# Plain fp32 products in place of split-operand products for the gated up projection and the attention scores, with the heads laid out for row quarters

### Which function is being tuned?

```python
    # gated feed-forward, H = 1024, D = 256
    up_gate = jnp.einsum('bsd,hd->bsh', x, W1)
    up_lin = jnp.einsum('bsd,hd->bsh', x, W3)
    hidden = jax.nn.silu(up_gate) * up_lin
    hidden = fwht(hidden)
    out = jnp.einsum('bsh,dh->bsd', hidden, W2)
...
    # attention, 16 query heads, 4 key heads, head width 16
    Q = rmsnorm((x @ Wq).reshape(B, T, HQ, Dh).transpose(0, 2, 1, 3))
    V = (x @ Wv).reshape(B, T, HKV, Dh).transpose(0, 2, 1, 3)
    K = rmsnorm(V)
    Q = Q.reshape(B, HKV, g, T, Dh)
    scores = jnp.einsum('bhgtd,bhsd->bhgts', Q, K)
    p = jax.nn.softmax(scores, axis=-1)
    y = jnp.einsum('bhgts,bhsd->bhgtd', p, V)
```

### Which lines change?

The up projection becomes one plain fp32 product for each weight tile and activation tile; the split of the weights at the start and of the activations in each turn goes. VectorE writes the normalised queries and keys once, in plain fp32, into slots of 32 columns (16 used), ordered so that one turn moves the four key heads of one group member. There are 8 turns of queries and 2 of keys for a sample (before, 16 and 4). ScalarE copies 4 halves' worth of turned queries in 2 instructions (before, 4), and VectorE the turned keys in 1 (before, 4). The scores of the four key heads run in the four row quarters of the array, 16 of 32 rows each holding data; a scores step now waits until all of its four banks are free, where before it waited for two at a time. The grouping of heads by step is another one, and the output weights are laid out to match.

```diff
-        w13hi = sb("w13hi", [P, 2, DT, HID], F32R)
-        w13raw = lent("w13raw", [P, 2, DT, HID])
-        w13lo = sb("w13lo", [P, 2, DT, HID], F32R)
-        x1hi = sb("x1hi", [P, DT, L], F32R)
-        x1lo = sb("x1lo", [P, DT, L], F32R)
+        w13 = sb("w13", [P, 2, DT, HID])
+        x1T = sb("x1T", [P, DT, L])
...
-        kpad = sb("kpad", [P, LT, HKV, 4, DH], F32R)
+        qpad = sb("qpad", [P, LT, G, HKV, 32])
+        kpad = sb("kpad", [P, LT, HKV, 32])
-        QT = sb("QT", [P, HKV, 2, L], F32R)
-        KT = sb("KT", [P, HKV, L], F32R)
+        QT = sb("QT", [P, G, L])
+        KT = sb("KT", [P, L])
...
-            def w13_upper(q):
-                act.wait_ge(s_wb[q], 16)
-                nc.scalar.activation(w13hi[:, q, :, :], w13raw[:, q, :, :], ACT.Copy).then_inc(i_w13hi, 1)
...
-                for h in range(HKV):
-                    last = nc.scalar.activation(QT[:, h, :, :], halves(bank[3 + h]), ACT.Copy)
-                    if h % 2:
-                        last.then_inc(S["c_qtc"], 1)
+                for p in range(2):
+                    nc.scalar.activation(QT[:, 2 * p:2 * p + 2, :], halves(bank[5 + p]), ACT.Copy)\
+                        .then_inc(S["c_qtc"], 1)
...
                 for q in range(2):
-                    for n, (w, v) in enumerate(((w13hi, x1hi), (w13hi, x1lo), (w13lo, x1hi))):
-                        for c in range(DT):
-                            last = mm(halves(bank[1 + h % 2])[:, q, :], w[:, q, c, h * P:(h + 1) * P], v[:, c, :],
-                                      start=c + n == 0, stop=c == DT - 1 and n == 2)
+                    for c in range(DT):
+                        last = mm(halves(bank[1 + h % 2])[:, q, :], w13[:, q, c, h * P:(h + 1) * P], x1T[:, c, :],
+                                  start=c == 0, stop=c == DT - 1)
...
-                def turn_heads(n, t):
-                    mm(halves(bank[3 + n // 2])[:, n % 2, t * P:(t + 1) * P],
-                       qpad[:, t, 2 * n:2 * n + 2, :, :].rearrange("p h s d -> p (h s d)"), identr[:, :],
-                       start=True, stop=True)
...
+                for t in range(LT):
+                    at(pe, "c_q", b, t + 1, 2)
+                    for g in range(G):
+                        tr(halves(bank[5 + g // 2])[:, g % 2, t * P:(t + 1) * P],
+                           qpad[:, t, g, :, :].rearrange("p h d -> p (h d)"), ident)
+                    last = tr(bank[7][:, t * P:(t + 1) * P], kpad[:, t, :, :].rearrange("p h d -> p (h d)"), ident)
...
-                for i in range(4):
-                    h, odd = 2 * pair + i // 2, i % 2
-                    r = slice(64 * odd, 64 * odd + 64)
-                    if n == 0 and i == 0:
-                        at(pe, "c_qtc", b, 2, 2)
-                    elif n and i % 2 == 0:
-                        at(pe, "c_p", b, 2 * n - 1 + i // 2, 8)
-                    last = mm(bank[3 + i][:, :], KT[r, h, t * P:(t + 1) * P],
-                              QT[r, h, :, :].rearrange("p g n -> p (g n)"), start=True, stop=True)
-                    if i % 2:
+                    at(pe, "c_qtc", b, 2, 2)
+                else:
+                    at(pe, "c_p", b, 2 * n, 8)
+                for h in range(HKV):
+                    r = slice(32 * h, 32 * h + 32)
+                    last = mm(bank[3 + h][:, :], KT[r, t * P:(t + 1) * P],
+                              QT[r, 2 * pair:2 * pair + 2, :].rearrange("p g n -> p (g n)"), start=True, stop=True)
+                    if h % 2:
                         last.then_inc(S["c_s"], 1)
...
-            def w13_rest(q):
-                dve.wait_ge(i_w13hi, q + 1)
-                V.tensor_tensor(w13lo[:, q, :, :], w13raw[:, q, :, :], w13hi[:, q, :, :].bitcast(F32), ALU.subtract)\
-                    .then_inc(i_w13, 1)
...
-            def a_x1lo(b):
-
-                at(dve, "a_x1hi", b, 1, 1)
-                V.tensor_tensor(x1lo[:, :, :], halves(bank[0]), x1hi[:, :, :].bitcast(F32), ALU.subtract)\
-                    .then_inc(S["a_x1T"], 1)
...
-                    for n, dst, lo in ((HQ, qn[:, t, :], 0), (HKV, kn[:, t, :], HQ)):
-                        heads = bank[3 + t][:, lo * DH:(lo + n) * DH].rearrange("p (h d) -> p h d", d=DH)
-                        ch.link(V.tensor_tensor(dst.rearrange("p (h d) -> p h d", d=DH), heads,
-                                                rs[:, t, lo:lo + n].unsqueeze(2).broadcast_to([P, n, DH]), ALU.mult))
-                    ch.settle()
-                    q = qn[:, t, :].rearrange("p (h d) -> p h d", d=DH)
-                    k = kn[:, t, :].rearrange("p (h d) -> p h d", d=DH)
-                    for s in (0, 2):
-                        ch.link(V.tensor_copy(kpad[:, t, :, s, :], k))
-                    ch.link(V.tensor_copy(qpad[:, t, :, 0:2, :], q.unsqueeze(2).broadcast_to([P, HQ, 2, DH])))
-                    ch.settle()
-                    V.tensor_tensor(kpad[:, t, :, 1, :], k, kpad[:, t, :, 0, :].bitcast(F32), ALU.subtract)
-                    V.tensor_tensor(qpad[:, t, :, 2:4, :], q.unsqueeze(2).broadcast_to([P, HQ, 2, DH]),
-                                    qpad[:, t, :, 0:2, :].bitcast(F32), ALU.subtract).then_inc(S["c_q"], 1)
+                    heads = bank[3 + t][:, 0:HQ * DH].rearrange("p (h g d) -> p g h d", g=G, d=DH)
+                    V.tensor_tensor(qpad[:, t, :, :, 0:DH], heads,
+                                    rs[:, t, 0:HQ].rearrange("p (h g) -> p g h", g=G).unsqueeze(3)
+                                    .broadcast_to([P, G, HKV, DH]), ALU.mult)
+                    heads = bank[3 + t][:, HQ * DH:QV].rearrange("p (h d) -> p h d", d=DH)
+                    V.tensor_tensor(kpad[:, t, :, 0:DH], heads,
+                                    rs[:, t, HQ:HQ + HKV].unsqueeze(2).broadcast_to([P, HKV, DH]), ALU.mult)\
+                        .then_inc(S["c_q"], 1)
...
-                for odd in range(2):
-                    for r in (slice(0, 64), slice(64, 128)):
-                        last = V.tensor_copy(KT[r, odd::2, :], halves(bank[7])[64 * odd:64 * odd + 64])
+                last = V.tensor_copy(KT[:, :], bank[7][:, 0:L])
```

More of the change, by code:

```diff
@@ L140, in mixed_kernel @@
         bias2 = sb("bias2", [P, CH])
-        store_c = lent("store_c", [P, 2 * HT * D])
-        qpad = sb("qpad", [P, LT, HQ, 4, DH], F32R)
-        sb("store_c_rest", [P, HT * D])
+        store_c = sb("store_c", [P, 2 * HT * D])
         mlp_sb = store_c[0:FO, HT * D:HT * D + MLP_COLS[-1]]
@@ L180, in mixed_kernel @@
         rs = sb("rs", [P, LT, HQ + HKV])
-        kpad = sb("kpad", [P, LT, HKV, 4, DH], F32R)
-        identr = sb("identr", [P, P], F32R)
+        qpad = sb("qpad", [P, LT, G, HKV, 32])
+        kpad = sb("kpad", [P, LT, HKV, 32])
         vaug = sb("vaug", [P, LT, HKV, 32])
-        QT = sb("QT", [P, HKV, 2, L], F32R)
-        KT = sb("KT", [P, HKV, L], F32R)
+        QT = sb("QT", [P, G, L])
+        KT = sb("KT", [P, L])
         yT = sb("yT", [P, G, L])
@@ L193, in mixed_kernel @@
         sq, = views(store_q, (LT, QV))
-        qn, kn = views(store_q, (LT, HQ * DH), (LT, HKV * DH))
         ytok, = views(store_q, (LT, HQ * DH))
@@ L237, in mixed_kernel @@
         i_dve, i_pool, i_pe, i_act = (sem("i_" + n) for n in ("dve", "pool", "pe", "act"))
-        i_w13hi, i_w13 = sem("i_w13hi"), sem("i_w13")
         i_w2 = sem("i_w2")
@@ L246, in mixed_kernel @@
         i_bout = sem("i_bout")
-        names = """a_full a_free a_u a_conv a_vT a_vtok a_Vr a_Yr a_Yi a_yx a_ln a_x1hi a_x1T a_dve a_pool a_var
+        names = """a_full a_free a_u a_conv a_vT a_vtok a_Vr a_Yr a_Yi a_yx a_ln a_x1T a_dve a_pool a_var
                    a_rstd a_kept a_Vi b_full b_free b_th b_g b_h b_ln b_x2T b_dve b_pool b_var b_rstd
@@ L302, in mixed_kernel @@
                    B.ln2 A.tr R.copy C.out0 C.out1 C.square B.tr""".split()
-        FIRST = """F.0 A.u0 F.1 F.2 A.u1 F.3 A.u2 A.vT F.4 A.real F.5 F.6 A.imag A.mix A.back A.out A.ln1
-                   A.ln2 A.tr F.7""".split()
+        FIRST = """F.0 A.u0 F.1 F.2 A.u1 F.3 A.u2 A.vT F.4 A.real F.5 A.imag A.mix A.back A.out A.ln1
+                   A.ln2 A.tr""".split()
         LAST_BUT_ONE = """R.ln1 B.up0 R.ln2 C.qv B.up1 R.tr B.up2 R.logit B.up3 S.send C.q B.up4 C.qt B.up5
@@ L363, in _ @@
             for q, src in enumerate((w1, w3)):
-                sp.dma_start(w13raw[:, q, :, :], src).then_inc(s_wb[q], 16)
+                sp.dma_start(w13[:, q, :, :], src).then_inc(s_wb[q], 16)
             for dst, src in ((wqv_sb[:, :, :], wqv), (wg_sb[:, :, :], wgate)):
                 sp.dma_start(dst, src).then_inc(s_wc, 16)
-            heads = wo.rearrange("(m a s) g d -> a s m g d", m=2, a=2)
-            for g in range(2):
-                for i in range(4):
-                    n = (4 * g + i) * DH
-                    sp.dma_start(wo_sb[n:n + DH, :, :], heads[i // 2, 0:DH, :, i % 2 * 2 + g, :]).then_inc(s_wc, 16)
+            for odd in range(2):
+                for h in range(HKV):
```

(33 more changed lines are left out.)

### What does the profiler show before the change?

One profiled execution on the slowest core, in us unless ns is written; L12 is line 12 of the kernel. 1 busy time (PEld: TensorE's weight loads), 2 busy tenths in 40 slices (PEclk: granted clock), 3 DMA queues, 4 the chain that ended last, 5 costly groups with the idle time before them and its releaser, 6 DMA issues. The chain is left out here.

```text
span 711.9 us, 10471 instructions
## 1 busy us (share of the span) xinstructions
PE 535.3 (75%) x3382; PEld 387.9 (54%) x3382; DVE 457.2 (64%) x1399; ACT 236.6 (33%) x463; POOL 337.8 (47%) x396
## 2 busy tenths in 40 slices
PE   3537888999999999999999997975633177670594
PEld 1325776767768668668668756643222155450362
DVE  3774655957987987987977977466424074550186
ACT  1211503525616615615616523522511043330000
POOL 2904303205115716716716717618463447777375
PEclk9568999999999999999999999896765587985698
DMA  9999930000000200200200200119000356652892
GB/s 346 355 274 319 385 121 1 0 1 1 1 1 0 81 17 0 87 8 0 89 6 0 85 0 7 59 47 355 25 12 4 111 167 203 214 180 103 353 406 74
DMA packets 46117, 80.08 MB, mean 113 GB/s; under 512 B 4438, under 2 KB 36258, under 8 KB 45568
## 3 DMA queue, kind: packets, MB, share of 16 engines
q1 hardware_dynamic: 35248, 57.14, 24.2%
q0 software_dynamic: 7680, 17.22, 6.8%
q10 hardware_dynamic: 3152, 5.26, 2.0%
HBM read 38.67 MB, written 45.68 MB: 118 GB/s over the span
## 5 line engine op out<-in xcount | busy, mean ns | idle before, releaser
L1476 POOL DMA_INDIRECT xdisp<-send,slots x96 | 99.1, 1032 | 31.1 <-issue 31.1
L492 ACT ACTIVATE store_c<-ps 128x1024 f32<-128x1024 f32 x64 | 61.3, 1025 | 58.3 <-PE ps L770 58.0
L1493 POOL DMA_INDIRECT routed<-mix_gy,mix_where x64 | 62.3, 973 | 34.6 <-issue 17.4
L713 PE MATMUL ps<-w_sb,hT 128*128 128x256 f32 x256 | 61.9, 392 | 2.2 <-DVE hT L1083 2.2
L702 PE MATMUL ps<-x1hi,w13hi 128*128 128x256 f32 x256 | 60.4, 317 | 3.3 <-DVE hT L1083 3.1
L1416 POOL TENSOR_TENSOR rstdA<-mvA,ln_eps 128x2 f32<-128x2 f32 x8 | 1.6, 195 | 127.7 <-DVE mvA L991 127.7
L1441 POOL TENSOR_TENSOR rs<-rs,mhalf 128x20 f32<-128x20 f32 x16 | 56.7, 3558 | 0.6
L713 PEld LDWEIGHTS ps<-w_sb,hT 128*128 128x128 f32 x256 | 48.1, 194 | 15.0 <-issue 5.0
L630 PE MATMUL ps<-xT,win 128*128 128x256 f32 (+1 forms) x192 | 53.4, 426 | 3.4 <-ACT uc L428 1.2
L873 PE MATMUL ps<-ident_sb,mix_gx 128*128 128x128 f32 x128 | 22.7, 335 | 42.4 <-DMA mix_gx<-xdisp 42.4
L702 PE MATMUL ps<-x1lo,w13hi 128*128 128x256 f32 x256 | 51.8, 284 | 0.0
(11 more groups left out here) (221 smaller groups left out, 1221.9 us busy)
## 6 DMA issues: line engine op xcount, KB each, us to landing
routed<-send SPq DMA_DIRECT2D x1, 12288.0 KB, 82.4
mix_wex<-routed SPq DMA_DIRECT2D x8, 1536.0 KB, 8.9
xdisp<-send SPq DMA_DIRECT2D x1, 8832.0 KB, 48.8
mix_gx<-xdisp SPq DMA_DIRECT2D x16, 552.0 KB, 4.5
mix_wex<-in_wexp SPq DMA_DIRECT2D x1, 6144.0 KB, 19.7
xtok<-in_x SPq DMA_DIRECT2D x1, 2048.0 KB, 17.8
w13raw<-in_w SPq DMA_DIRECT2D x2, 1024.0 KB, 20.8
out<-mix_lnE ACTq DMA_DIRECT2D x8, 256.0 KB, 2.2
```

Of the source, the lines that this page charges most:

```text
L492: nc.scalar.activation(prob[n % 2][:, 2 * p:2 * p + 2, :], ps[:, 3 + 2 * p:5 + 2 * p, :], ACT.Exp)\
L713: last = mm(halves(bank[1])[:, t, :], hT[:, h, t * P:(t + 1) * P], w2_sb[:, h, :], start=h == 0, stop=h == HT - 1)
L1476: Gp.indirect_dma_start(out=xdisp, out_offset=bass.IndirectOffsetOnAxis(ap=slots[:, t, k:k + 1], axis=0), in_=send[:, t, :], in_offset=Non ...
L1493: Gp.indirect_dma_start(out=routed, out_offset=bass.IndirectOffsetOnAxis(ap=where[:, j, i:i + 1], axis=0), in_=gy[:, j % YBUF, i, :], in_o ...
```

### How long did it take before?

| what | value |
|---|---|
| median of 3 runs | 716.29 us (714.33 to 717.79) |
| the profiled execution | 713.67 us, its span 711.9 us |
| PE busy | 535.3 us, 75% |
| DVE busy | 457.2 us, 64% |
| ACT busy | 236.6 us, 33% |
| POOL busy | 337.8 us, 47% |
| stretch 288 to 340 us, about one turn | PE 48.84, DVE 43.15, ACT 24.11, POOL 26.73 of 52 us, TensorE clock 1.00 |
| stretch 496 to 712 us, experts and final sums | PE 117.32, DVE 94.06, ACT 42.61, POOL 127.55 of 216 us, TensorE clock 0.74 |
| waits of PE from 100 to 480 us | 5.6 us for the padded queries, 3.7 us for the turned keys, 3.6 us for exponentials, 1.4 us for the remainders of x, 4.8 us for the normalised rows of B |
| exponential on ACT | 1,025 ns each, 64 of them |

### Faster or slower?

Run time went up by 0.8%.

The kernel after takes 721.73 us, the median of 9 runs, against 715.84 us for the kernel before: a ratio of 1.008, 95% interval 1.0066 to 1.0094. It is 0.8% slower. The range on record (709 to 739 us) holds the time, and the direction is the one forecast.

What follows compares the result with a forecast made beforehand. The prediction took TensorE's passes to set the pace of a turn. Its terms, 19 - 13 + 16 + 8 - 10 - 6 - 5, summed to +9 us, giving 725 us, range 709 to 739.

Steps and rivals of the forecast that it cites:

- TensorE's work sets the pace of the turns: In a turn TensorE is busy 49 of 52 us; VectorE's 43 us matter only where TensorE waits for it.
- The up step: Up products in the turns: four plain ones take 1.78 us against 1.49, over 64 steps +19 us.
- Turning the heads: Head turns in each sample: ten plain ones take 1.25 us, about -1.6 us for each of 8 samples, -13 us.
- The scores step: Scores in the turns: four plain products in row quarters take 1.2 us against 0.7, +2 us a sample, +16 us.
- The wait for all four banks: Scores in the turns: a step starts only after both exponentials of 1.0 us, +1 us a sample, +8 us.
- The waits that shrink: TensorE's waits for padded queries, turned keys and the remainder of x shrink, together -1.5 us a turn, -10 us.
- The last sample: In the last sample, where nothing fills in, the shorter chain on VectorE gives about -6 us.
- The start: Before the mixer's spectra, the weights' remainder (2.29 us after a 2.07 us wait) goes: -5 us.
- The five terms of the turns: In the turns: up products +19, turning -13, scores +16, bank wait +8, shrinking waits -10 us.
- the savings outside the turns: Outside the turns: -6 us in the last sample and -5 us at the start.
- The step that failed is the second: Start and last sample: VectorE's shorter work there was taken as time saved, -5 and -6 us.

### Why was the prediction right, and where its terms were off?

The main cause of the measured 0.8%: the plain fp32 up products cost TensorE more than the split ones. Put alone into the kernel before, they make it slower by 0.66% (720.83 us). With the new heads, they take the ratio to the kernel before from 0.9994 to 1.008 where a scores step waits for all four banks, and from 0.9947 to 1.0021 where it waits for two at a time.

Two parts of about half a per cent stand beside it and nearly cancel. With the new heads, a scores step that waits for all four banks costs 0.5 to 0.6% (1.0021 to 1.008 with plain up products, 0.9947 to 0.9994 with split ones). The new layout of the heads gives about as much back: with the up products split and the two-bank wait kept, the kernel took 712.22 us, ratio 0.9947. The three together give the +0.8%. They aren't independent everywhere: put alone into the kernel before, with its old heads, the wait for four banks cost 1.0% (723.24 us, 0.66 to 1.34%). And the layout was run as one piece: whether its gain comes from the fewer turns, from the work taken off VectorE and ScalarE, or from the scores in quarters, no run separates.

Point by point, with the forecast first:

- That TensorE's work sets the pace of the turns was right. VectorE's busy time fell by 50 us in all and by 6.7 us in a stretch of 52 us, and yet the turns as a whole grew by 7.6 us in the traces. VectorE's saving shows only where TensorE had waited for it.
- The up step was forecast at 1.78 us against 1.49, +19 us. It measured 1.73 against 1.49: +1.9 us a turn, +15 us over 64 steps. Four plain products of 128 x 256 take as long as some 14 fast ones. A plain product takes 0.43 us and a fast one 0.124, a ratio of 3.5, so three fast products win by little. The Trainium skill, "FP8 and Floating Point Precision", section "TensorE Precision Notes", says that true fp32 is made of four passes through the array; the measured ratio of 3.5 lies near that, if a fast product is one pass, which that section doesn't say.
- Turning the heads was forecast at -1.6 us a sample, with 1.25 us for the ten plain turns; they took 1.09 us. Between the kernel with plain up products alone and the kernel after, the stretch from one spectrum product in front of the turns to the up step behind them went from 4.33 to 2.81 us, -1.5 us with 0.16 of waiting in it. Right.
- The scores step was forecast at 1.2 us and took 1.07 against 0.66: +1.6 us a sample for the +2 forecast. One plain product of 512 columns over the whole array takes 0.86 us (from 293.69 to 294.55 us in the kernel after), so four in a row would take about 3.4 us (an estimate from that row); in row quarters they took 1.07, an overlap of 3.2. The Trainium skill, "TensorE: Matmul & The Clock Gate", section "Measured speedup vs the span model", gives 3.07 for four row tiles of 512 columns; the trace agrees roughly.
- The wait for all four banks was forecast at +1 us a sample, +8 us. In a steady turn PE waited 1.03 us there where it had waited 0.37 us before, so +0.65, or +5 us; from 100 to 480 us the waits of scores for exponentials grew from 3.6 to 8.7 us. With two banks awaited at a time and all else as in the kernel after, the kernel took 718.35 us, 3.4 us less. It isn't more, since in a full turn the two pairs then no longer overlap: the step lasts 1.97 us instead of 1.07 and takes back what the earlier start gives. With split up products the same change gave 0.48 us a steady turn, with plain ones 0.16.
- The waits that shrink were forecast at -1.5 us a turn. From 100 to 480 us those for queries, keys, hidden rows and the remainder of x fell from 12.9 to 2.1 us. Right. With the up products alone changed they had already fallen to 5.8 us, and that is much of why that part costs 0.66% and not the 2% of its +15 us.
- The last sample was forecast at -6 us and gave 0.1. The first scores step does come 2.9 us earlier after the sample's turned rows, but the way from the first scores step to the fourth grew from 9.6 to 12.1 us, and the stretch behind the fourth by 0.4 us. On this way only three groups of other products stand between the steps. The waits for exponentials grew by 1.5 us (0.75 to 2.07 + 0.22), and the second and third scores steps lasted 1.0 us longer (from one row's start to the next one's 1.64 and 1.15 us before, 2.02 and 1.75 after, at granted clocks of 0.50 to 0.58 in both). The wait for four banks is part of this only: with two banks awaited at a time the way is 10.9 us, and with split up products that change took it from 11.9 to 11.7 us. PE's timeline of the kernel after, the first three scores steps of that sample:

```profile
501.88 1.14 PE L741 MATMUL ps<-QT,KT 32*128 32x512 f32 x8 [1.27 <-ACT QT L468]
505.10 2.09 PE L741 MATMUL ps<-QT,KT 32*128 32x512 f32 x8 [2.07 <-ACT store_c L479]
...
509.27 1.82 PE L741 MATMUL ps<-QT,KT 32*128 32x512 f32 x8 [0.22 <-ACT store_c L479]
```

The same three in the kernel before:

```profile
497.06 1.22 PE L770 MATMUL ps<-QT,KT 64*128 64x512 f32 x4 [2.89 <-DVE KT L1135]
499.04 1.71 PE L770 MATMUL ps<-QT,KT 64*128 64x512 f32 x4 [0.75 <-ACT store_c L492]
...
502.54 1.22 PE L770 MATMUL ps<-QT,KT 64*128 64x512 f32 x4
```

- The start was forecast at -5 us and gave nothing. The forecast took both the instruction for the weights' remainder (2.29 us) and VectorE's wait of 2.07 us before it as saved. The wait stayed, behind another result: VectorE now waits 2.11 us for ScalarE's copy of TensorE's product (`uc`), which began at about the same time as before (43.69 against 43.87 us). VectorE's timeline of the kernel after:

```profile
44.42 0.69 DVE L992 TENSOR_TENSOR pr<-Kr,uc 128x512 f32<-128x512 f32 x1 [2.11 <-ACT uc L428]
```

  So VectorE reached the spectra only 1.9 us earlier (44.42 against 46.29 us), and the products behind them began at 51.57 us instead of 53.43. But the output product then ran at a granted clock of 0.50, which is 1.2 GHz, and took 3.75 us; in the kernel before the clock had risen to 1.00, 2.4 GHz, by then, and it took 1.97. That is 1.8 us back. The stretches that hold it, first of the kernel after, then of the kernel before:

```profile
56.00:60.00 4.00, 3.75 (x8) 2.50 (x8) 0.11 (x2) 0.00 (x0) 0.00 (x0) 0.50 1.12 260
```

```profile
57.00:60.00 3.00, 1.97 (x8) 1.44 (x8) 0.87 (x2) 0.00 (x0) 0.00 (x0) 1.00 1.19 254
```

In both, TensorE had waited long for the spectra (7.9 and 10.1 us) and then worked for 3 to 4 us before this product. Of the seven kernels traced, the three with the shorter start (the kernel after, the one with the plain up products alone, and the kernel after with two banks awaited at a time) all ran it at about 0.50, in 3.7 us. Of the four with the old start three ran it in 1.97 us, and the one with the new heads alone in 3.75. So the earlier arrival goes with the later rise of the clock, but the same start has met both levels, and with one record of each kernel no more can be said.

So that the total was so near is in part luck. The five terms of the turns (up products, turning, scores, bank wait, shrinking waits) summed to +20 us and measured some +15, -11, +13, +5 and -11, together +11; the traced turns grew by 7.6 us, six of the eight by 1.4 to 1.8 us each, while the first and the last shrank by 0.6 and 1.0. So the costs in the turns were set too high, and the savings outside the turns, forecast at -11 us, measured none; the two errors nearly cancelled. The step that failed is the second: it took savings on VectorE at the start and in the last sample as savings of the whole, without asking what waits next there. At the start that was the copy on ScalarE, and then the clock; in the last sample it was the exponentials and the longer scores steps.

About 0.3 us of the 1.5 us by which a steady turn grew aren't covered by these terms (up products +1.9, scores +1.6, banks +0.65, turning without its wait -1.35, waits -1.6), and no run assigned them.

### What carries over to other kernels?

When a kernel alternates between TensorE and ScalarE through a few PSUM banks, count what a coarser wait does to the two engines' overlap as well as the products: here a wait changed in two lines cost as much as the new layout gave. A change of several parts that comes out near zero can hold a gain and a loss of half a per cent each; run the parts apart. And where a step is bounded by one engine, work taken from another is worth only the waits that the rows name.

### What did the runs show of the hardware that was not expected?

- Four plain fp32 products of 512 columns in row quarters overlapped well where all four were released together, in 1.07 us; they took 1.97 us where the second pair was released by a later exponential.
- The costs of the plain products were partly taken up by waits: +1.9 us of product time in a turn made the turn 0.95 us longer.
- TensorE's clock can turn a gain in front of it to nothing: 1.9 us earlier at the start, and 1.8 us more for the output product (eight records), which ran at 0.50 and not at 1.00. It did so in all three traces with the shorter start and in one of four with the old one.
